# LayerNorm sums from the ScalarE accumulator in a six-pass graph kernel, and centring one tile later

## The chip, the core and the metric

The kernel runs on one core of a Trainium2 chip. The metric is the time of one execution on the device, in microseconds (us). Five engines run their own instruction streams and meet at semaphores: PE (TensorE, matmul), DVE (VectorE), ACT (ScalarE), POOL (GpSimd, here almost only a source of gathers) and SP (SyncE, a queue of plain transfers).

## The reference

Four graph layers stand one after the other over 100,000 nodes of 64 features, with 50,000 edges sorted by destination. Each is followed by a residual and a layer norm:

```
x = _layernorm(x + _L0_gnn_ref(...))   # two GCN convolutions
x = _layernorm(x + _L1_gnn_ref(...))   # one GCN convolution, leaky relu
x = _layernorm(x + _L2_gnn_ref(...))   # two rounds of messages and a GRU cell
x = _layernorm(x + _L3_gnn_ref(...))   # one GCN convolution, relu

def _layernorm(x, axis=-1, eps=1e-05):
    m = jnp.mean(x, axis=axis, keepdims=True)
    v = jnp.var(x, axis=axis, keepdims=True)
    return (x - m) / jnp.sqrt(v + eps)
```

So a norm needs, for each node, the sum of its 64 features and the sum of the squares of the 64 centred features.

## The kernel before, in words

The nodes are cut into 98 tiles of 1,024. A tile is 128 partitions by 8 nodes by 64 features, 128x512 in the rows. Six passes run over the 98 tiles, called l = 0 to 5 in the code: 0 and 1 are the two convolutions of the first layer, 2 is the second layer, 3 and 4 are the two gated rounds (`GRU = (3, 4)`), 5 is the last layer. Four of them end in a norm: `LN = (1, 2, 4, 5)`. Pass 4 is the second gated layer.

Every engine walks the tiles in a loop over `k in range(SLOTS)`, four tiles to an iteration, and its order within a tile is written out by hand. `tile_at(i, k, lag)` names a tile that lies `lag` steps behind, so one step of DVE serves several tiles at once. Each engine does its instructions strictly in the order of the code. Nothing else schedules.

A tile of an ungated pass (0, 1, 2, 5) goes: POOL issues five gathers into `rows` (L1649), up to four tiles ahead. DVE builds one-hot tables `oh` (L1874) and scales the tile's own nodes into `hs` (L2002). PE transposes `hs` and adds the gathered rows into `psA`, which gives the semaphore `combined`. ACT copies `psA` to `aT` (L1742). One tile later PE multiplies `aT` by the weights into `psB`. In pass 2 ACT also copies `psB` to `za` (L1748) for DVE. Two steps behind (`Z`) DVE makes `z`, the sum of residual and result (L2023 and L2026 in pass 2), and then centres it in `centre`.

A norm in these passes: `centre` sums `z` on DVE (L1881) and subtracts the mean into `xc` (L1883). ACT squares `xc` into `sq` in one instruction of 128x512 (L1691, `square`). A step later DVE sums the squares (L1891, `variance`). ACT takes the root (L1697, `deviation`). DVE takes the reciprocal and multiplies (L1937, L1946, `normalise`, lag `NORM`).

A tile of pass 4 goes: DVE scales the state into `pair_t` and builds six one-hot pieces (L1871). PE transposes the pair and gathers into `psB`. ACT copies `psB` to `bT` (two, L1713) and `psA` to `aT` (two, L1716). PE multiplies both by the gate weights into `psG`, in two halves g = 0 and 1. For each half ACT does a sigmoid into `rz` (L1724), DVE a product and a sum (L1967, L1972), ACT a tanh into `n_t` (L1729). Then DVE makes the new state in `new_state` (L1914, L1917, L1921, L1924, where `z` comes out), sums an older tile's squares into `v4` (L1891), normalises a still older one (L1946) and centres the tile at hand (L1881, L1883). Every fourth tile it also takes the inverse roots of four tiles together, in twelve short linked instructions (`inverse_roots`, from L1903).

## Time and profile before

| | |
|---|---|
| median of 3 runs | 5306.68 us (5306.2 to 5309.73) |
| profiled execution | 5307.36 us, of which its span is 5305.5 us |
| busy over the span | PE 88%, DVE 76%, ACT 28%, POOL 62% |

| pass | stretch looked at, us | PE busy | DVE busy | ACT busy | POOL busy |
|---|---|---|---|---|---|
| 0 | 560 to 1150 | 93% | 56% | 9% | 76% |
| 1 | 1200 to 1800 | 94% | 96% | 22% | 77% |
| 2 | 1900 to 2500 | 85% | 96% | 28% | 73% |
| 3 | 2600 to 3500 | 100% | 59% | 41% | 63% |
| 4 | 3600 to 4600 | 94% | 86% | 40% | 57% |
| 5 | 4700 to 5250 | 97% | 98% | 23% | 76% |

The passes have different limits, so the 88% and 76% of the first table say little. A change to the norm has to be read pass by pass, in time per tile: 98 tiles to a pass make 0.01 us a tile worth about 1 us. Matmuls are pipelined and the profile models their ends, so a busy PE is not a PE at its peak. The time from the launch to the first instruction and after the last, 1.9 us here, is in the time and not in the span.

### The profile page before, as it was taken

What the parts mean: (1) busy time and instruction counts of PE and PEld (TensorE: products, weight loads), DVE (VectorE), ACT (ScalarE), POOL (GpSimd) and SP (SyncE); (2) the same over time, 40 slices, a digit from 0 to 9 for tenths busy, and PEclk for the clock granted to TensorE, in tenths of its full rate; (3) what the DMA queues carried; (4) which work ended last, traced back from release to release, by engine and by line L of the source; (5) the groups of instructions that cost most, each with busy time, mean ns of one, the idle gap of its engine ahead of it and who ended that gap; (6) DMA issues with size and microseconds to landing.
All of it is one profiled execution on the core that took longest, in us unless ns stands there. A gap on an engine that the chain in (4) does not pass through costs nothing.

```text
span 5305.5 us, 89328 instructions
## 1 busy us (share of the span) xinstructions
PE 4682.6 (88%) x24939; PEld 3697.3 (70%) x24939; DVE 4033.5 (76%) x8734; ACT 1497.7 (28%) x3042; POOL 3312.2 (62%) x3261
## 2 busy tenths in 40 slices
PE   3675999989999788888799999989999999989998
PEld 3454667666666566666688888878777777757776
DVE  6554555549999899999655555557888888889999
ACT  1222000002222122222344444434334433312222
POOL 2332777767777677777566666636555555367776
PEclk9877999999999999999899999999999999989999
DMA  3554444434544433333333333323343333333333
GB/s 83 144 141 131 110 108 107 107 98 141 148 147 144 118 93 95 98 95 95 75 84 79 82 80 79 83 75 85 99 101 97 96 98 100 80 96 109 109 105 100
DMA packets 574806, 545.74 MB, mean 103 GB/s; under 512 B 342473, under 2 KB 343117, under 8 KB 574629
## 3 DMA queue, kind: packets, MB, share of 16 engines
q1 hardware_dynamic: 473958, 440.58, 27.4%
q0 software_dynamic: 100768, 104.32, 11.5%
q8 instruction: 24, 0.39, 0.0%
q14 instruction: 56, 0.45, 0.0%
HBM read 356.82 MB, written 187.77 MB: 103 GB/s over the span
## 4 chain that ended last, share of the span: by engine, by line
DVE 22%; PE 21%; issue 10%; POOL 9%; DVEq 2%; ACT 1%; DMA 1%; ACTq 0%; POOLq 0%; SPq 0%
POOL rows L1649 9%; PE psG L2121 7%; PE psG L2123 7%; PE psB L2107 4%; DVE oh L1874 3%; DVE st_t L1881 2%; DVE oh L1871 2%; PE psA L2100 2%; DVE d L1967 1%; DVE m L1917 1%; DVE d L1921 1%; DVE d L1914 1%; DVE z L2023 1%; DVE v L1891 1%; DVE out_w L1946 1%
## 5 line engine op out<-in xcount | busy, mean ns | idle before, releaser
L2149 PE MATMUL psA<-oh,rows 128*64 128x192 f32 (+9 forms) x7840 | 1648.3, 361 | 55.1 <-DMA rows<-xs,src_c 43.5
L2149 PEld LDWEIGHTS psA<-oh,rows 128*64 128x64 f32 (+1 forms) x7840 | 1200.2, 164 | 507.2 <-issue 112.0
L1649 POOL DMA_INDIRECT rows<-x,src_c x980 | 986.2, 1006 | 427.7 <-issue 296.5
L2121 PE MATMUL psG<-ra,aT 128*128 128x256 f32 x3136 | 959.7, 387 | 0.0
L2123 PE MATMUL psG<-rb,bT 83*128 83x256 f32 x3136 | 936.8, 379 | 0.0
L1649 POOL DMA_INDIRECT rows<-v,src_g x588 | 601.6, 1023 | 476.6 <-PE psB L2107 271.3
L1649 POOL DMA_INDIRECT rows<-x,src_g x588 | 598.0, 1017 | 380.4 <-PE psB L2107 188.2
L2121 PEld LDWEIGHTS psG<-ra,aT 128*128 128x128 f32 x3136 | 580.3, 190 | 128.7 <-issue 45.1
L2123 PEld LDWEIGHTS psG<-rb,bT 83*128 83x128 f32 x3136 | 595.7, 190 | 87.9
L1649 POOL DMA_INDIRECT rows<-h1s,src_c x490 | 490.4, 1001 | 164.5 <-issue 164.2
L1649 POOL DMA_INDIRECT rows<-xs,src_c x490 | 481.1, 982 | 162.1 <-issue 142.9
L1691 ACT ACTIVATE sq<-xc 128x512 f32<-128x512 f32 x392 | 245.3, 626 | 1151.5 <-DVE xc L1883 1151.5
L1967 DVE TENSOR_TENSOR d<-rz,psG 128x256 f32<-128x256 f32 x392 | 163.6, 417 | 449.4 <-ACT rz L1724 449.2
L1742 ACT COPY aT<-psA 128x512 f32<-128x512 f32 x392 | 229.9, 586 | 925.5 <-PE psA L2149 925.4
L1874 DVE TENSOR_SCALAR oh<-place,dst_c,s_dst 128x384 f32<-128x384 f32 (+4 forms) x980 | 472.4, 546 | 16.1 <-PE psA L2149 15.1
L1874 DVE TENSOR_SCALAR oh<-place,dst_c,norm_c 128x384 f32<-128x384 f32 (+4 forms) x980 | 461.0, 536 | 21.6 <-PE psA L2149 9.3
L2107 PE MATMUL psB<-oh,rows 128*64 128x168 f32 (+1 forms) x2352 | 405.1, 325 | 74.1 <-DVE oh L1871 60.2
L2139 PE MATMUL psA<-ident,hs 128*128 128x128 f32 x1568 | 252.4, 284 | 232.4 <-DVE hs L2002 230.0
L2165 PE MATMUL psB<-bw,aT 128*128 128x128 f32 x3136 | 454.1, 288 | 0.0
L2165 PEld LDWEIGHTS psB<-bw,aT 128*128 128x128 f32 x3136 | 379.4, 191 | 88.8 <-issue 88.8
L2107 PEld LDWEIGHTS psB<-oh,rows 128*64 128x64 f32 x2352 | 319.6, 143 | 130.3 <-DVE oh L1871 64.5
L2139 PEld LDWEIGHTS psA<-ident,hs 128*128 128x128 f32 x1568 | 170.7, 141 | 286.3 <-DVE hs L2002 158.3
(159 smaller groups left out, 5595.7 us busy)
## 6 DMA issues: line engine op xcount, KB each, us to landing
x<-out_w SPq DMA_DIRECT2D x196, 256.0 KB
hd<-x SPq DMA_DIRECT2D x196, 256.0 KB
x<-out_w SPq DMA_DIRECT2D x98, 260.0 KB
hd<-x SPq DMA_DIRECT2D x98, 260.0 KB
xs<-res_t SPq DMA_DIRECT2D x98, 256.0 KB, 6.5
hd<-xs SPq DMA_DIRECT2D x98, 256.0 KB
h1s<-out_w SPq DMA_DIRECT2D x98, 256.0 KB
hd<-h1s SPq DMA_DIRECT2D x98, 256.0 KB
```

Source lines behind the costliest of these rows:

```text
L1649: nc.gpsimd.indirect_dma_start(rows[r][:, k, D:D + w], None, layer_in[l], bass.IndirectOffsetOnAxis(ap=of[:, e:e + 1], axis=0)).then_inc(r ...
L1691: nc.scalar.activation(sq_t[a.q][:, :, :], xc_t[a.r][:, :, :], ACT.Square).then_inc(n_squared, 1)
L1742: nc.scalar.copy(aT[a.q][:, 0:512], psA[a.q][:, :]).then_inc(yT_set, 1)
L1871: ins = V.tensor_scalar(oh[a.q][:, c], place_n[:, c], dst_g[:, e], None, ALU.is_equal)
L1874: ins = V.tensor_scalar(one_hot_at(a.q, k), place[:, :, low:high], dst_c[:, e], scale[:, e], ALU.is_equal, ALU.mult)
L1967: V.tensor_tensor(d3_t[g][:, :, :], rz[u2.q][:, g * HN:(g + 1) * HN, 0:D], psG[g][:, :, 3 * D:GW], ALU.mult).then_inc(n_prod, 1)
L2107: ins = nc.tensor.matmul(psB[c][0:D, low - 512 * c:high - 512 * c], rows[a.r][:, e, D:2 * D], oh[a.q][:, low:high], start=True, stop=True)
L2121: nc.tensor.matmul(psG[g][:, j, :], aT[b.q][:, c], RA[r2][:, :], start=True, stop=False)
L2123: ins = nc.tensor.matmul(psG[g][:, j, :], bT[b.r][:, c], RB[r2][:, :], start=False, stop=True)
L2139: nc.tensor.matmul(psA[q][:, j * P:(j + 1) * P], hs[q][:, j * P:(j + 1) * P], ident[:, :], start=(j == 0), stop=False, is_transpose=True, ...
L2149: ins = nc.tensor.matmul(quarter(sums, e), row, one, start=False, stop=(e == KS - 1 and g == 1), skip_group_check=True)
L2165: ins = nc.tensor.matmul(psB[q][:, :].rearrange("p (g j d) -> p j g d", g=2, d=D)[:, j, :, :], aT[q][:, j * P:(j + 1) * P], BW[w][:, :].re ...
```

## The change

Three things are rewritten. In all four norm passes `square` becomes eight ACT instructions, one for each of a partition's eight nodes, each over 64 elements, with a second output that receives the sum of the 64 results. `variance` on DVE is gone, and what waited for its semaphore `n_var` now waits for `n_squared`. In pass 4 alone the sums of `z` also come from eight such ACT instructions (an identity, whose full result goes to `sq` and is not used), in place of the DVE reduction at the head of `centre`. And in pass 4 `centre` moves from the step that makes `z` to the next one (`GCENTRE`), and the norm with it from lag 6 to 7.

```diff
-        Z, VAR, NORM = 2, 3, 4
-        GSTATE, GVAR, GNORM = 2, 3, 6
+        Z, NORM = 2, 4
+        GSTATE, GCENTRE, GNORM = 2, 3, 7
...
-                late = {0: 2, 3: 0, 4: 4}.get(l, 2)
+                late = {0: 2, 3: 0, 4: 5}.get(l, 2)
...
                         act.wait_ge(n_centred, n + 1)
-                        if not a.early:
-                            act.wait_ge(n_var, n - 1)
-                        nc.scalar.activation(sq_t[a.q][:, :, :], xc_t[a.r][:, :, :], ACT.Square
-                                             ).then_inc(n_squared, 1)
+                        if l in GRU:
+                            out = v4[:, a.r * NPP:(a.r + 1) * NPP]
+                            if not peeled(a.step) or a.step:
+                                act.wait_ge(newton, NEWTON * a.step)
+                        else:
+                            out = st_t[a.q][:, 2, :]
+                        for j in range(NPP):
+                            ins = nc.scalar.activation(sq_t[a.q][:, j, :], xc_t[a.r][:, j, :], ACT.Square,
+                                                       accum_out=out[:, j:j + 1])
+                        ins.then_inc(n_squared, 1)
...
-                        act.wait_ge(n_var, ln_base(l) + a.no + 1)
+                        act.wait_ge(n_squared, ln_base(l) + a.no + 1)
...
-                                square(tile_at(i, k, GSTATE))
-                    pipeline(act, body, GSTATE if l in LN else 1)
+                                square(tile_at(i, k, GCENTRE))
+                                c = tile_at(i, k, GSTATE)
+                                if c.there:
+                                    n = ln_base(l) + c.no
+                                    act.wait_ge(z_ready, n + 1)
+                                    if not c.early:
+                                        act.wait_ge(n_centred, n - 1)
+                                    for j in range(NPP):
+                                        ins = nc.scalar.activation(sq_t[c.q][:, j, :], z_t[c.q][:, j, :],
+                                                                   ACT.Identity, accum_out=st_t[c.q][:, 0, j:j + 1])
+                                    ins.then_inc(n_sum, 1)
+                    pipeline(act, body, GCENTRE if l in LN else 1)
...
-                dve.wait_ge(z_ready, n + 1)
-                V.tensor_reduce(st[:, 0, :], z[:, :, :], AX.X, ALU.add).then_inc(n_sum, 1)
+                if l not in GRU:
+                    dve.wait_ge(z_ready, n + 1)
+                    V.tensor_reduce(st[:, 0, :], z[:, :, :], AX.X, ALU.add).then_inc(n_sum, 1)
+                if l in GRU and (not peeled(a.step) or a.step):
+                    dve.wait_ge(finished, TILES * l + a.no - 3)
                 dve.wait_ge(n_sum, n + 1)
...
-            def variance(l, a):
-                n = ln_base(l) + a.no
-                dve.wait_ge(n_squared, n + 1)
-                out = v4[:, a.r * NPP:(a.r + 1) * NPP] if l in GRU else st_t[a.q][:, 2, :]
-                V.tensor_reduce(out, sq_t[a.q][:, :, :], AX.X, ALU.add).then_inc(n_var, 1)
...
-                                b, c = tile_at(i, k, GVAR), tile_at(i, k, GNORM)
-                                if b.there:
-                                    variance(l, b)
+                                b, c = tile_at(i, k, GCENTRE), tile_at(i, k, GNORM)
...
                                 if c.there:
                                     normalise(l, c)
-                                if u2.there:
-                                    centre(l, u2)
+                                if b.there:
+                                    centre(l, b)
```

The order on ACT in pass 4, one tile's step from the copies to the end of the norm's share, is this before:

```order
L1713 COPY bT<-psB 64x8x64 x2
L1716 COPY aT<-psA 128x512 x2
L1724 ACTIVATE rz<-psG 128x512
L1729 ACTIVATE n_t<-d 128x256
L1724 ACTIVATE rz<-psG 128x512
L1729 ACTIVATE n_t<-d 128x256
L1691 ACTIVATE sq<-xc 128x512
```

and this after:

```order
L1719 COPY bT<-psB 64x8x64 x2
L1722 COPY aT<-psA 128x512 x2
L1730 ACTIVATE rz<-psG 128x512
L1735 ACTIVATE n_t<-d 128x256
L1730 ACTIVATE rz<-psG 128x512
L1735 ACTIVATE n_t<-d 128x256
L1696 ACTIVATE sq,v<-xc 128x64 x8
L1746 ACTIVATE sq,st_t<-z 128x64 x8
```

Sixteen small instructions now stand between the second tanh and the next tile's copies, where one large one stood. The order on DVE in pass 4, from the new state to the centring, is this before:

```order
L1914 TENSOR_TENSOR d<-hd,n_t 128x512
L1917 TENSOR_TENSOR m<-d,rz 128x512
L1921 TENSOR_TENSOR d<-m,n_t 128x512
L1924 TENSOR_TENSOR z<-d,res_t 128x512
L1891 TENSOR_REDUCE v<-sq 128x8
L1946 TENSOR_TENSOR out_w<-xc,y 128x512
L1881 TENSOR_REDUCE st_t<-z 128x8
L1883 SCALAR_TENSOR_TENSOR xc<-st_t,z 128x512
```

and this after:

```order
L1927 TENSOR_TENSOR d<-hd,n_t 128x512
L1930 TENSOR_TENSOR m<-d,rz 128x512
L1934 TENSOR_TENSOR d<-m,n_t 128x512
L1937 TENSOR_TENSOR z<-d,res_t 128x512
L1959 TENSOR_TENSOR out_w<-xc,y 128x512
L1902 SCALAR_TENSOR_TENSOR xc<-st_t,z 128x512
```

Both reductions are gone, and the last row now centres the tile of the step before. On ACT in pass 2 the square, the root and the two copies follow one another in this way before:

```order
L1691 ACTIVATE sq<-xc 128x512
L1697 ACTIVATE st_t<-st_t,eps 128x8
L1739 REGISTER_ALU
L1742 COPY aT<-psA 128x512
L1748 COPY za<-psB 128x512
```

and in this after:

```order
L1696 ACTIVATE sq,st_t<-xc 128x64 x8
L1703 ACTIVATE st_t<-st_t,eps 128x8
L1755 REGISTER_ALU
L1758 COPY aT<-psA 128x512
L1764 COPY za<-psB 128x512
```

The copy to `za`, for which DVE waits, keeps its place behind the norm's share, which is now eight instructions.

## Rows read from the trace of the kernel before

**Rows 1.** Busy time in passes 1 and 5: stretch, length, then PE, PEld, DVE, ACT, POOL.
```profile
1200.00:1800.00 600.00, 566.91 (x3035) 415.76 (x3034) 577.57 (x1190) 132.51 (x276) 460.12 (x460) 1.00 0.49 146
4700.00:5250.00 550.00, 531.37 (x2842) 389.43 (x2841) 539.25 (x1034) 126.01 (x259) 418.80 (x431) 1.00 0.39 108
```

**Rows 2.** POOL's gathers: pass 1 with what they waited for, then pass 5.
```profile
L1649 POOL DMA_INDIRECT rows<-h1s,src_c x460: 940/945/1167, 1199.7 to 1799.7; - x154
...
  issue: 139.9, 459
...
L1649 POOL DMA_INDIRECT rows<-x,src_c x431: 940/944/1165, 4699.3 to 5248.9; - x144
```

**Rows 3.** The chain that ended last, within 4800 to 5200 us (pass 5).
```profile
by line: POOL rows L1649 76.2%; issue 23.9%
```

**Rows 4.** Timeline of pass 1: start, length, engine, idle before.
```profile
1506.21 0.59 ACT L1742 COPY aT<-psA 128x512 f32<-128x512 f32 x1 [1.13 <-PE psA L2149]
```

**Rows 5.** Timeline of pass 2: one step of a tile on DVE and ACT.
```profile
2170.19 0.68 DVE L2002 TENSOR_TENSOR hs<-hd,s_big 128x512 f32<-128x512 f32 x1
2170.79 0.68 DVE L2023 SCALAR_TENSOR_TENSOR z<-za 128x512 f32<-128x512 f32 x1
...
2174.28 0.68 DVE L1891 TENSOR_REDUCE st_t<-sq 128x8 f32<-128x512 f32 x1
2174.47 0.63 ACT L1691 ACTIVATE sq<-xc 128x512 f32<-128x512 f32 x1 [3.88 <-DVE xc L1883]
2174.87 0.16 DVE L1863 TENSOR_TENSOR norm_c<-s_dst,rows 128x5 f32 x1
...
2177.28 0.59 ACT L1748 COPY za<-psB 128x512 f32<-128x512 f32 x1 [0.82 <-PE psB L2165]
2177.42 0.68 DVE L2002 TENSOR_TENSOR hs<-hd,s_big 128x512 f32<-128x512 f32 x1
```

**Rows 6.** Timeline of pass 4: one step of a tile on DVE and ACT.
```profile
4085.25 0.68 DVE L1946 TENSOR_TENSOR out_w<-xc,y 128x512 f32<-128x512 f32 x1
4085.84 0.68 DVE L1881 TENSOR_REDUCE st_t<-z 128x8 f32<-128x512 f32 x1
4086.56 0.69 DVE L1883 SCALAR_TENSOR_TENSOR xc<-st_t,z 128x512 f32<-128x512 f32 x1
...
4089.52 0.42 ACT L1729 ACTIVATE n_t<-d 128x256 f32<-128x256 f32 x1 [4.56 <-DVE d L1972]
4089.85 0.58 ACT L1724 ACTIVATE rz<-psG 128x512 f32<-128x512 f32 x1
...
4091.44 0.42 ACT L1729 ACTIVATE n_t<-d 128x256 f32<-128x256 f32 x1 [1.01 <-DVE d L1972]
4091.76 0.61 ACT L1691 ACTIVATE sq<-xc 128x512 f32<-128x512 f32 x1
...
4092.28 1.04 ACT L1713 COPY bT<-psB 64x512 f32<-64x512 f32 x2
...
4093.22 1.06 ACT L1716 COPY aT<-psA 128x512 f32<-128x512 f32 x2
```

**Rows 7.** Timeline of pass 4 on DVE: ends of the step with the inverse roots.
```profile
4071.53 0.68 DVE L1891 TENSOR_REDUCE v<-sq 128x8 f32<-128x512 f32 x1
...
4075.26 0.69 DVE L1946 TENSOR_TENSOR out_w<-xc,y 128x512 f32<-128x512 f32 x1
```

**Rows 8.** One instruction's first and last start: L1967, two a tile (pass 4); L1929 (pass 3).
```profile
L1967 DVE TENSOR_TENSOR d<-rz,psG x147: 400/418/423, 3707.5 to 4499.0; 128x256 f32<-128x256 f32 x147
...
L1929 DVE TENSOR_TENSOR out_w<-m,n_t x98: 691/692/693, 2601.6 to 3557.6; 128x512 f32<-128x512 f32 x98
```

**Rows 9.** Groups of instructions on ACT by size: busy us, mean ns, idle before.
```profile
L1691 ACT ACTIVATE sq<-xc 128x512 f32<-128x512 f32 x392 | 245.3, 626 | 1151.5 <-DVE xc L1883 1151.5
...
L1729 ACT ACTIVATE n_t<-d 128x256 f32<-128x256 f32 x392 | 163.4, 417 | 724.7 <-DVE d L1972 724.7
...
L1675 ACT ACTIVATE root<-dg 128x8 f32<-128x8 f32 x98 | 20.0, 204 | 0.0
```

More of the change, by code:

```diff
@@ L1425, in build @@
         z_copied, z_acted, z_ready = own("z_copied"), own("z_acted"), own("z_ready")
-        n_sum, n_centred, n_squared, n_var = own("n_sum"), own("n_centred"), own("n_squared"), own("n_var")
+        n_sum, n_centred, n_squared = own("n_sum"), own("n_centred"), own("n_squared")
         n_std, n_rstd, newton = own("n_std"), own("n_rstd"), own("newton")
@@ L1978, in body @@
                             if l in LN:
-                                b, c = tile_at(i, k, GVAR), tile_at(i, k, GNORM)
-                                if b.there:
-                                    variance(l, b)
+                                b, c = tile_at(i, k, GCENTRE), tile_at(i, k, GNORM)
                                 group = Tile(i - 1, 0)
                                 if k == GNORM - SLOTS and group.there:
-                                    dve.wait_ge(n_var, ln_base(l) + (min(TILES, group.no + SLOTS) if peeled(i)
+                                    dve.wait_ge(n_squared, ln_base(l) + (min(TILES, group.no + SLOTS) if peeled(i)
                                                                      else group.no + SLOTS))
@@ L1994, in body @@
                         for k in range(SLOTS):
-                            a, z, b, c = (tile_at(i, k, lag) for lag in (0, Z, VAR, NORM))
+                            a, z, c = (tile_at(i, k, lag) for lag in (0, Z, NORM))
                             if a.there:
@@ L2034, in body @@
                                 centre(l, z)
-                            if l and b.there:
-                                variance(l, b)
                     pipeline(dve, body, NORM if l else Z)
```

## The prediction

> **What bounds the kernel now.** I read the busy times by pass first, then the gathers, then one step of the timeline in passes 2 and 4. The norm runs in passes 1, 2, 4 and 5, and each has its own limit.
>
> Passes 1 and 5 look bound by DVE: it is busy 577.57 of 600 us and 539.25 of 550 [rows 1]. But POOL waits for no engine there. In pass 1 all 459 pauses before its gathers, 139.9 us, are "issue" [rows 2]. Start to start, pass 1 needs 600.0 us / 459 x 5 = 6.54 us a tile and pass 5 549.6 / 430 x 5 = 6.39 [rows 2]. The chain of pass 5 consists of POOL alone [rows 3]. POOL may run four tiles ahead and never gets there. So POOL's gathers set the pace of 1 and 5, and DVE, though nearly full, follows.
>
> Pass 2 is slower: one step, from one `hs` to the next, takes 2177.42 - 2170.19 = 7.23 us [rows 5]. DVE goes through it without a pause worth naming, so DVE bounds pass 2.
>
> Pass 4 takes (4499.0 - 3707.5) / 73 = 10.84 us a tile, while pass 3, with the same matmuls and no norm, takes (3557.6 - 2601.6) / 97 = 9.86 [rows 8]. ACT waits 4.56 us for DVE before the first tanh of a tile [rows 6]. The ring is DVE's order plus the trips to ACT between the halves. Once in four tiles it also holds the inverse roots. From the sum of squares to the normalising it is then 4075.26 - 4071.53 = 3.73 us [rows 7], against the 0.59 from 2174.28 to 2174.87 that such a reduction holds its successor back [rows 5], so 3.14 more. An ordinary step of pass 4 is thus 10.84 - 3.14 / 4 = 10.06.
>
> **The price of a small ACT instruction** is what all else depends on, and no instruction of this trace writes an accumulator. Call it x, start to start, for one of the eight. The length grows by (626 - 417) / 256 = 0.82 ns an element [rows 9]. From its start to the next one's, the 512-element square takes 4092.28 - 4091.76 = 0.52 us and the 256-element tanh 4089.85 - 4089.52 = 0.33 [rows 6]. Less their elements (0.42 and 0.21), 0.10 to 0.12 is fixed. So 64 elements cost 0.05 + 0.11 = 0.16 if the accumulator comes free. That is the lower bound. If writing the sum out is one more pass through the engine, with no elements to speak of, it adds one more fixed part: 0.25 to 0.27. If that pass runs to its end, it costs a whole 8-element instruction, 0.204 [rows 9]: 0.36 beside an overlapped piece. If nothing overlaps, 0.417 - 192 x 0.82 ns = 0.26 for the piece and 0.204 for the pass make 0.46, the upper bound. I take x = 0.25, since the overlap of 0.1 us is what ACT's rows show wherever its next instruction is ready.
>
> The Trainium skill (VectorE: DVE Perf Modes, the section on the TRN2 errata) speaks against the change: on ScalarE an instruction from SBUF to SBUF pays 224 cycles at 1.2 GHz beside its elements, and tiles should have 512 or more. By it a piece costs 0.24 us, and with a second instruction of that cost for the accumulator (0.19) x would be an estimated 0.43 and the sum some 5600 us. The rows agree with its table as a length (0.61 for 512) but not as a distance, which is 0.52.
>
> **The change part by part.** Pass 2: DVE loses the sum of squares, 0.59 a step [rows 5], which leaves 6.64. Two other rings then appear. The first runs through PE: from the start of `hs` to the end of `za` it is 2177.87 - 2170.19 = 7.68, and from `z` to the next `hs` 2177.42 - 2170.79 = 6.63, less 0.59. Both together serve two tiles: 6.86 a tile. The second is new. `za` stands on ACT behind the squares. From `z` to the square is 2174.47 - 2170.79 = 3.68 [rows 5]. Then come 8x, the root (about 0.2), the copy to `aT` (0.47, half of 4093.22 - 4092.28 [rows 6]), `za` (0.59) and 0.05 to hand over. That is 4.99 + 8x = 6.99 with x = 0.25. It ends last: (6.99 - 7.23) x 98 = -23.5 us.
>
> Pass 4: DVE's ordinary step loses 0.59 and the sum of `z`, 0.72 (4085.84 to 4086.56 in [rows 6]), and centring now waits for the normalising right ahead of it, +0.12 (0.72 with such a wait against 0.60 without [rows 6]). That leaves 10.06 - 1.19 = 8.87, and 12.0 in the step with the roots. ACT's ring, which had 4.56 us to spare, grows: copies 0.94 + 0.94, sigmoid to tanh 1.59, tanh to sigmoid 0.33, again 1.59, tanh to the squares 0.32 [rows 6], together 5.71, and now 16x where one square was: 9.71 with x = 0.25. PE needs 9.86 on the mean of four. Four steps take 12.0 + 3 x 9.71 = 41.1, or 10.28 a tile, over PE's 9.86: (10.28 - 10.84) x 98 = -55 us. Behind the sixteen pieces on ACT are the copies of the next tile, for which PE's next transposes wait; while ACT's ring is near PE's, they are in time. SP's store of pass 4 moves from 4 tiles behind to 5 because the norm does. It still follows the state load of the same step, and no transfer is added.
>
> Passes 1 and 5: the 0.59 that DVE loses is hidden by POOL's pace, so I price it at nothing. Without that cover it would be 0.59 x 98 = 58 us in each. ACT's `aT` copy waits 1.13 us for PE now [rows 4], and the eight squares delay it by about 8x - 0.52 = 1.5. Its reader comes after the next tile's matmuls, most of a tile later, so nothing follows. POOL's single gathers last from 0.94 to 1.17 us [rows 2]; if they meet DVE's work at other moments, a pass can move by 0.1 us a tile, 10 us either way.
>
> The ends: the last tile of each norm has eight pieces where a square and a reduction stood, and in pass 4 one step more: about +4 in all.
>
> Sum against the profiled execution: 5307.4 (a span of 5305.5 and 1.9 around it, 0.7 above the median of the runs) - 23.5 - 55 + 4 = 5233 us.
>
> **The rivals.**
> - *The pieces cost more* (x = 0.36). Then pass 2 is 4.99 + 2.88 = 7.87 (+63), ACT's ring in pass 4 is 11.47 and four steps are 46.4 (11.6 a tile, +75), the ends +8: 5453 us. It decides from x = 0.29 on, where pass 2's loss and pass 4's gain cancel. For it: no row shows the second output. Against it: the overlap of neighbouring ACT instructions in rows 6.
> - *Nothing overlaps* (x = 0.46). Pass 2 becomes 8.67 (+141), pass 4 13.07 (+219), the ends +12: 5679 us. Against it stands the same overlap. The table of the Trainium skill named above, read as distances, comes nearest to this case.
> - *The accumulator is free* (x = 0.16). Pass 2 stops at the ring through PE, 6.86 (-36), pass 4 at PE's 9.86 (-96): 5175 us.
> - *DVE bounds passes 1 and 5 as well.* With its 96 and 98% [rows 1] and a cheap x it would give 58 in each beside the free case: some 5060 us. Against it: POOL, which waits for nobody [rows 2, 3].
>
> **How the numbers follow.** My forecast (x from 0.22 to 0.28) has a chance of 0.58; x near 0.36 0.20; near 0.46 0.09; free 0.09; DVE everywhere 0.04. Each 0.01 us in x is some 20 us of time, so the likeliest case alone spans 5180 to 5300. For 8 in 10 the range takes in the free case and x = 0.36: 5160 to 5465. It leaves out the slowest case and the fastest. Faster by over 0.2% (some 11 us, about what a measurement of this kernel can tell): the forecast, the free case and DVE everywhere make 0.71, less 0.05 for a ring longer than I read it: 0.66. Within 0.2%: 0.04. Slower: 0.30.
>
> **What would show it.** The groups on ACT give x directly: eight starts from the first square to the next instruction. Passes 1 and 5 should keep their distance of gathers within 0.1 us a tile. In pass 2 a wait of DVE's `z` for `za` should appear, and the step be near 6.99. In pass 4 ACT's wait of 4.56 before the first tanh should shrink to the product and sum themselves, with short steps near 9.7 and one in four near 12. I would be wrong if x exceeds 0.29, or if ACT's longer share holds up PE's transposes in pass 4, which would show as PE waiting for `aT`.

## The result, and the profile after

The changed kernel takes 5227.62 us (median of 4 runs, 5219.81 to 5233.36), the kernel before 5308.20 (4 runs, 5306.20 to 5309.76). The ratio is 0.9847, with a 95% interval of 0.983 to 0.9864: 81 us faster. The forecast was 5233, with a range of 5160 to 5465. The profiled execution took 5233.36 us (a span of 5231.2), the one of before 5307.36: 74 us less, where the sum said 74.5. The sum comes within a microsecond of that execution, but two of its terms, pass 4 and passes 1 and 5, do not hold. The rows by pass show it.

**The price x.** The groups on ACT, with busy us, mean ns and the idle time before:

```profile
L1696 ACT ACTIVATE sq<-xc 128x64 f32<-128x64 f32 x3136 | 753.9, 241 | 1081.8 <-DVE xc L1902 1081.8
...
L1696 ACT ACTIVATION_READ_ACCUMULATOR sq<-xc 128x1 f32 x3136 | 585.2, 187 | 0.0
```

They answer to L1691 in [rows 9]. One line of code has become two instructions: the piece, and a second that reads the accumulator out. The timeline of pass 2 (start, length, engine, idle before) gives their distance, and the ring that they stand in:

```profile
2175.46 0.69 DVE L2034 SCALAR_TENSOR_TENSOR z<-za 128x512 f32<-128x512 f32 x1 [0.23 <-ACT za L1764]
...
2179.07 0.26 ACT L1696 ACTIVATE sq<-xc 128x64 f32<-128x64 f32 x1 [3.64 <-DVE xc L1902]
2179.23 0.19 ACT L1696 ACTIVATION_READ_ACCUMULATOR sq<-xc 128x1 f32 x1
...
2179.32 0.24 ACT L1696 ACTIVATE sq<-xc 128x64 f32<-128x64 f32 x1
...
2180.99 0.29 ACT L1703 ACTIVATE st_t<-st_t,eps 128x8 f32<-128x8 f32 x1
2181.18 0.56 ACT L1758 COPY aT<-psA 128x512 f32<-128x512 f32 x1
2181.53 0.68 DVE L2013 TENSOR_TENSOR hs<-hd,s_big 128x512 f32<-128x512 f32 x1
2181.65 0.58 ACT L1764 COPY za<-psB 128x512 f32<-128x512 f32 x1
2182.26 0.69 DVE L2034 SCALAR_TENSOR_TENSOR z<-za 128x512 f32<-128x512 f32 x1
```

Eight pieces take 2180.99 - 2179.07 = 1.92 us, so x = 0.24. From there the root, `aT` and `za` follow without a pause, and `z` starts as `za` ends: the ring of the forecast, with 4.99 + 8 x 0.24 = 6.91 us. In this step `hs` ends on DVE at the same moment (2181.53 + 0.68). A wait of `z` for `za` shows in one step of four: 15 times in 2000 to 2400 us, 0.23 us each. Against [rows 5], where `za` waited 0.82 us for PE, it now waits for nothing but its turn on ACT.

The length of a step over the pass, from the first and last `hs` (duration min/median/max, then first and last start):

```profile
L2013 DVE TENSOR_TENSOR hs<-hd,s_big x65: 675/679/681, 1952.7 to 2396.4; 128x512 f32<-128x512 f32 x65
```

(2396.4 - 1952.7) / 64 = 6.93 us.

**Pass 4.** The first product of a tile on DVE, one cycle of four steps in the timeline:

```profile
4059.46 0.40 DVE L1980 TENSOR_TENSOR d<-rz,psG 128x256 f32<-128x256 f32 x1
...
4069.00 0.42 DVE L1980 TENSOR_TENSOR d<-rz,psG 128x256 f32<-128x256 f32 x1 [0.39 <-ACT rz L1730]
...
4078.57 0.42 DVE L1980 TENSOR_TENSOR d<-rz,psG 128x256 f32<-128x256 f32 x1 [0.32 <-ACT rz L1730]
...
4088.14 0.42 DVE L1980 TENSOR_TENSOR d<-rz,psG 128x256 f32<-128x256 f32 x1 [0.39 <-ACT rz L1730]
...
4099.90 0.40 DVE L1980 TENSOR_TENSOR d<-rz,psG 128x256 f32<-128x256 f32 x1
```

Three steps of 9.54, 9.57 and 9.57, in which DVE waits for ACT's sigmoid, and one of 11.76 with the inverse roots, in which it doesn't: 10.11 on the mean, against 10.84 from [rows 8]. ACT's wait before the first tanh of a tile, 4.56 us in [rows 6], has shrunk as forecast:

```profile
4079.55 0.42 ACT L1735 ACTIVATE n_t<-d 128x256 f32<-128x256 f32 x1 [1.01 <-DVE d L1985]
```

**Passes 1 and 5.** POOL's gathers (count, shortest/median/longest in ns, first and last start), what they waited for, and who waited for them. Pass 1:

```profile
L1649 POOL DMA_INDIRECT rows<-h1s,src_c x470: 940/944/1726, 1199.5 to 1798.9; - x157
...
  issue: 143.3, 470
...
  PE psA L2158: 33.5, 82
```

Pass 5:

```profile
L1649 POOL DMA_INDIRECT rows<-x,src_c x340: 940/945/1726, 4699.5 to 5149.0; - x170
...
  issue: 103.6, 340
...
  PE psA L2158: 42.5, 68
```

Pass 1 is at 599.4 / 469 x 5 = 6.39 us a tile, pass 5 at 449.5 / 339 x 5 = 6.63. POOL still waits for no engine, and the chain of pass 5 is still POOL's:

```profile
by line: POOL rows L1649 77.0%; issue 23.1%
```

So what bounds the pass is as in [rows 2, 3], yet its pace is not. The longest gather has gone from 1.17 to 1.73 us, and now PE waits for rows, 42.5 us in 68 waits. POOL's busy time shows the same on the mean: in pass 5 a gather went from 418.80 / 431 = 0.972 us [rows 1] to 346.62 / 340 = 1.019, in pass 1 from 460.12 / 460 = 1.000 to 456.92 / 470 = 0.972, and five such gathers make a tile.

Pass 2, counted by gathers in the same stretch, first of before, then of after:

```profile
L1649 POOL DMA_INDIRECT rows<-x,src_c x386: 938/1017/1337, 1900.0 to 2449.3; - x193
```

```profile
L1649 POOL DMA_INDIRECT rows<-x,src_c x397: 940/1027/1373, 1900.0 to 2449.1; - x199
...
  issue: 121.0, 397
```

That is 7.13 and 6.93 us a tile. (The 7.23 of [rows 5] is a step of the settled pass; its beginning was quicker.)

| pass | before, us a tile | after | times 98 | forecast |
|---|---|---|---|---|
| 1 | 6.54 | 6.39 | -15 | 0 (10 either way) |
| 2 | 7.13 | 6.93 | -20 | -23.5 |
| 4 | 10.84 | 10.11 | -72 | -55 |
| 5 | 6.39 | 6.63 | +24 | 0 (10 either way) |

Together -83, and the executions differ by -74: some +9 lie at the ends and where passes meet, for which +4 was set. Pass 5 is slower by more than twice what was allowed for, and passes 1 and 4 make up for it. Where the expectations below say 6.65 for pass 5, the count starts at 4650 us and not at 4700.

### The profile page after: what moved, and what is told of

Same layout as the page of the kernel before. It is cut to its first block, busy times and chain, and to the rows that moved or that the text cites. A ratio compares the mean times of both kernels' runs of the same rounds, so it can differ in the third digit from the quotient of the medians.

```text
span 5231.2 us, 96146 instructions
## 1 busy us (share of the span) xinstructions
PE 4626.7 (88%) x24939; PEld 3675.8 (70%) x24939; DVE 3745.1 (72%) x8244; ACT 2176.7 (42%) x10490; POOL 3367.2 (64%) x3261
## 4 chain that ended last, share of the span: by engine, by line
PE 21%; ACT 14%; DVE 12%; POOL 10%; issue 8%; DVEq 1%; DMA 1%; ACTq 0%; POOLq 0%; SPq 0%
POOL rows L1649 10%; PE psG L2130 7%; PE psG L2132 7%; ACT sq L1696 5%; PE psB L2116 4%; ACT sq L1746 2%; PE psA L2109 2%; ACT rz L1730 2%; DVE d L1980 1%; DVE d L1985 1%; DVE st_t L1898 1%; DVE z L2034 1%; ACT aT L1722 1%; ACT bT L1719 1%; DVE xc L1902 1%
## 5 line engine op out<-in xcount | busy, mean ns | idle before, releaser
L1649 POOL DMA_INDIRECT rows<-x,src_c x980 | 1029.1, 1050 | 393.2 <-issue 321.4
L1696 ACT ACTIVATE sq<-xc 128x64 f32<-128x64 f32 x3136 | 753.9, 241 | 1081.8 <-DVE xc L1902 1081.8
L1649 POOL DMA_INDIRECT rows<-v,src_g x588 | 624.8, 1063 | 388.1 <-PE psB L2116 182.2
L1696 ACT ACTIVATION_READ_ACCUMULATOR sq<-xc 128x1 f32 x3136 | 585.2, 187 | 0.0
L1649 POOL DMA_INDIRECT rows<-h1s,src_c x490 | 477.0, 973 | 162.8 <-issue 162.5
L1890 DVE TENSOR_SCALAR oh<-place,dst_c,s_dst 128x384 f32<-128x384 f32 (+4 forms) x980 | 459.3, 534 | 15.8 <-PE psA L2158 14.8
L2116 PE MATMUL psB<-oh,rows 128*64 128x168 f32 (+1 forms) x2352 | 387.6, 315 | 31.8 <-DVE oh L1887 17.9
```

The lines of the kernel that those rows point to most:

```text
L1649: nc.gpsimd.indirect_dma_start(rows[r][:, k, D:D + w], None, layer_in[l], bass.IndirectOffsetOnAxis(ap=of[:, e:e + 1], axis=0)).then_inc(r ...
L1696: ins = nc.scalar.activation(sq_t[a.q][:, j, :], xc_t[a.r][:, j, :], ACT.Square, accum_out=out[:, j:j + 1])
L1890: ins = V.tensor_scalar(one_hot_at(a.q, k), place[:, :, low:high], dst_c[:, e], scale[:, e], ALU.is_equal, ALU.mult)
L2116: ins = nc.tensor.matmul(psB[c][0:D, low - 512 * c:high - 512 * c], rows[a.r][:, e, D:2 * D], oh[a.q][:, low:high], start=True, stop=True)
```

## The experiments

What had to be explained is pass 5. Two theories: ACT's eight pieces hold something up there; or the lighter DVE puts its work at other moments against the gathers, and the gathers last longer for it. The rest tests the price x, the rings and the roots. Each comparison is with the kernel before on the same chip; its median was 5306 to 5307 us each time.

**Pass 5 as before, the rest changed**

```diff
+        OLD = (5,)
...
+                        if l in OLD:
+                            nc.scalar.activation(sq_t[a.q][:, :, :], xc_t[a.r][:, :, :], ACT.Square
+                                                 ).then_inc(n_squared, 1)
+                            return
...
+                            if l in OLD and b.there:
+                                variance(l, b)
```

> Pass 5 alone has its old norm again (one square on ACT, the sum of squares on DVE); passes 1, 2 and 4 keep the new one. In the changed kernel pass 5 takes 6.65 us a tile against 6.39 before. If the new norm in pass 5 itself is the cause, by whatever way, pass 5 returns to 6.39 and the whole to 5228 - 0.26 x 98 = 5202 us (5195 to 5210). If pass 5 is slow for what the passes ahead of it leave behind, it stays at 6.65 and the whole at 5228.

5202.23 us (5201.35 to 5214.14), ratio 0.9809 (0.9793 to 0.9826), 25 below the changed kernel. Pass 5:

```profile
L1654 POOL DMA_INDIRECT rows<-x,src_c x353: 941/947/1174, 4699.4 to 5149.8; - x177
```

450.4 / 352 x 5 = 6.40 us a tile. So the loss comes with pass 5's own new norm, and not from the passes ahead of it.

**The pieces stay, and DVE gets a sum back that nobody uses**

```diff
+            def spare_sum(l, a):
+                dve.wait_ge(n_squared, ln_base(l) + a.no + 1)
+                V.tensor_reduce(st_t[a.q][:, 4, :], xc_t[a.r][:, :, :], AX.X, ALU.add)
...
+                            if l == 5 and b.there:
+                                spare_sum(l, b)
```

> All of the change, and in pass 5 DVE also keeps a reduction of the old size in the old place, whose result nothing uses. Theory A (phase): POOL's gathers get longer because the lighter DVE meets them with its one-hots at other moments; with DVE's old order back, pass 5 returns to about 6.39 us a tile and the whole to some 5202. Theory B (pieces): the sixteen more ACT instructions a tile slow POOL or PE by themselves; then pass 5 stays at 6.65 or more and the whole at 5228.

5210.10 us (5204.15 to 5212.33), ratio 0.9815 (0.9799 to 0.9831).

```profile
L1649 POOL DMA_INDIRECT rows<-x,src_c x353: 941/947/1168, 4699.5 to 5149.7; - x177
```

6.40 us a tile with all eight pieces on ACT. More work on DVE made the pass quicker; the pieces are not the cause. (The whole is 8 us above the kernel before this one and above the 5202 expected, though pass 5 has the same pace; the runs of either spread over 8 to 13 us.)

**One square of 512 and no sum at all in pass 5**

```diff
+                        if l == 5:
+                            nc.scalar.activation(sq_t[a.q][:, :, :], xc_t[a.r][:, :, :], ACT.Square
+                                                 ).then_inc(n_squared, 1)
+                            return
```

The last norm's root is then taken of one square a node.

> All of the change, but in pass 5 ACT squares a tile in one instruction again and nobody sums the squares (the root is taken of one square a node, so the sum over the features is left out of the last norm). DVE is as light as in the changed kernel and the small pieces are gone. Theory A (phase): pass 5 stays near 6.65 us a tile, the whole near 5228. Theory B (pieces): pass 5 returns to 6.39, the whole to some 5202.

5223.44 us (5216.79 to 5229.61), ratio 0.9846 (0.9829 to 0.9862).

```profile
L1649 POOL DMA_INDIRECT rows<-x,src_c x343: 940/947/1735, 4699.0 to 5149.9; - x172
```

6.59 us a tile: the loss without the pieces. What brings it is the sum that DVE no longer does.

**Only pass 4 changed**

The code is that of the first experiment, with one line otherwise:

```diff
+        OLD = (1, 2, 5)
```

> Only pass 4 has the new norm; passes 1, 2 and 5 have the old one. If the passes are separate, passes 1, 2 and 5 take what they took before and pass 4 some 66 us less, as in the changed kernel: 5308 - 66 = 5242 us (5235 to 5250). If the gain of pass 4 depended on the others, it would lie outside that.

5247.04 us (5244.51 to 5250.36), ratio 0.9885 (0.9868 to 0.9901). By itself the new pass 4 is worth 59.7 us, and the time lies in the range expected. Its last pass did not run quite as before:

```profile
L1654 POOL DMA_INDIRECT rows<-x,src_c x350: 940/947/1461, 4699.6 to 5149.7; - x175
```

450.1 / 349 x 5 = 6.45, with code that makes 6.39 elsewhere. Pass 5 depends on how it is entered, too.

**Dearer pieces in passes 2 and 4**

```diff
+                                                       bias=nought[:, 0:1] if l in (2, 4) else 0.0,
...
-                                                                   ACT.Identity, accum_out=st_t[c.q][:, 0, j:j + 1])
+                                                                   ACT.Identity, bias=nought[:, 0:1],
+                                                                   accum_out=st_t[c.q][:, 0, j:j + 1])
```

> The changed kernel, but in passes 2 and 4 (the second norm and the second gated layer's sums) each small accumulating instruction of ScalarE takes its bias from a column of zeros instead of a constant 0; the result is the same. Ring theory (in passes 2 and 4 the price x of a small piece, 0.24 us from start to start, sets the step through ScalarE's ring): the nearest pair of rows puts a bias from memory at some 0.09 us on an instruction, so x goes to about 0.33; pass 2's step becomes 4.99 + 8 x 0.33 = 7.63 (from 6.93, +69 us over its 98 steps), pass 4's three plain steps 5.71 + 16 x 0.33 = 10.99 and its mean with the roots' step 11.24 (from 10.11, +111 us): 5408 us, slower than the kernel before by 100, and pass 5 unchanged. If the bias costs nothing from start to start, or the pieces lie beside other work: 5228 us. Bounds in between follow 180 us per 0.09.

5405.37 us (5402.92 to 5408.78), ratio 1.0186 (1.0169 to 1.0203): the same change, at x = 0.33, is 99 us slower than the kernel before. The piece and `hs` of pass 2:

```profile
L1697 ACT ACTIVATE sq<-xc,nought 128x64 f32<-128x64 f32 x1568 | 521.3, 333 | 363.3 <-DVE xc L1906 363.3
```

```profile
L2017 DVE TENSOR_TENSOR hs<-hd,s_big x59: 676/680/687, 1951.6 to 2396.2; 128x512 f32<-128x512 f32 x59
```

333 - 241 = 92 ns more a piece. Pass 2's step is 444.6 / 58 = 7.67 us (7.63 expected). Pass 4's steps:

```profile
4102.00 0.42 DVE L1984 TENSOR_TENSOR d<-rz,psG 128x256 f32<-128x256 f32 x1 [0.30 <-ACT rz L1732]
...
4113.05 0.42 DVE L1984 TENSOR_TENSOR d<-rz,psG 128x256 f32<-128x256 f32 x1 [0.35 <-ACT rz L1732]
...
4135.88 0.41 DVE L1984 TENSOR_TENSOR d<-rz,psG 128x256 f32<-128x256 f32 x1
```

11.05 for a plain step (10.99 expected); the last row, 22.83 after the second, closes a plain step, taken as 11.05 too, and the step with the roots, which leaves 11.78 for that. So ACT's rings set these steps, and the break-even lies between 0.24 and 0.33.

**In pass 5 hs ahead of the one-hots**

```diff
-                                one_hot(l, a)
+                                if l == 5:
+                                    dve.wait_ge(combined, TILES * l + a.no - 1)
+                                else:
+                                    one_hot(l, a)
...
+                                if l == 5:
+                                    one_hot(l, a)
```

> The changed kernel, but in pass 5 VectorE scales the outgoing rows (hs) before it builds the one-hots of the next tile, and not after; the same instructions. Theory of the moment (a gather of GpSimd's lasts longer or not by where VectorE's one-hots fall against it, and the lost 29 us of pass 5 come from where the lighter VectorE now puts them): the pace of pass 5 leaves 6.65 us a tile, most likely for 6.4 to 6.5, and the whole is at 5203 to 5215 us; it could also get worse, to 6.8 (5243). Theory of the load (what counts is how much VectorE or ScalarE does in a tile): the pace stays at 6.65 and the time at 5228, within 5.

5234.66 us (5231.06 to 5240.14), ratio 0.9864 (0.9848 to 0.988).

```profile
L1649 POOL DMA_INDIRECT rows<-x,src_c x332: 940/1020/1459, 4699.8 to 5148.9; - x166
```

449.1 / 331 x 5 = 6.78 us a tile, and the median gather lasts 1.02 us where it lasted 0.945. The same instructions at another moment change the gathers, which speaks against load alone. It is weak evidence by itself: the time is only 7 us above the changed kernel's, with runs that overlap, and the next two kernels show that pass 5 moves by 0.1 us a tile unedited. The likelier direction was guessed wrong.

**Two Newton rounds in the inverse roots, not three**

```diff
-NEWTON = 12
+NEWTON = 9
...
-                for _ in range(3):
+                for _ in range(2):
```

> The changed kernel with two Newton rounds in the inverse root in place of three (nine linked small operations instead of twelve), so the norm's factor is less exact. Theory (in pass 4 one step in four holds the inverse roots and is set by VectorE, 10.76 us where the other three are 9.89): three linked operations of about 0.23 us less bring that step towards 10.1, pass 4's mean from 10.11 to 9.94, and the time to about 5211 us. Rival (all four steps are set by ScalarE's ring or by TensorE, and VectorE's roots lie beside them): no change, 5228 within 5. In passes 1, 2 and 5 the roots lie beside other work on either theory.

5204.87 us (5202.76 to 5205.81), ratio 0.9809 (0.9793 to 0.9826): 23 us less than the changed kernel. The step with the roots, from one first product to the next:

```profile
4081.22 0.42 DVE L1980 TENSOR_TENSOR d<-rz,psG 128x256 f32<-128x256 f32 x1 [0.39 <-ACT rz L1730]
...
4092.46 0.41 DVE L1980 TENSOR_TENSOR d<-rz,psG 128x256 f32<-128x256 f32 x1
```

11.24 us against 11.76 (the 10.76 and 9.89 of the expectation were misread; the steps are 11.76 and 9.56), which is 0.13 a tile or 13 us of the 23. DVE sets that step and ACT the others. Most of the other 10 lie in pass 5, whose code had not changed:

```profile
L1649 POOL DMA_INDIRECT rows<-x,src_c x346: 940/944/1724, 4699.6 to 5149.8; - x173
```

450.2 / 345 x 5 = 6.52 us a tile, 0.11 less than in the changed kernel.

**Pass 2's squares taken a tile later**

```diff
-                            elif l:
+                            if l == 2:
+                                square(tile_at(i, k, 2))
+                            elif l:
                                 square(a)
+                            if l:
                                 deviation(tile_at(i, k, 2))
```

> The changed kernel, but in pass 2 ScalarE takes the squares of the tile before instead of the new one (squares of tile n-2, its deviation behind them), so the copy za of the next product no longer stands behind the new tile's squares. Theory (pass 2's step of 6.93 us is the ring through VectorE's z, the eight squares, za and TensorE): the eight pieces leave the ring and the next bound shows, TensorE and its waits at about 6.86: 5221 us. If pass 2 is set by ScalarE's whole work or by VectorE instead, it stays at 6.93 (5228); if the later root makes the outgoing rows late, up to 7.2 (5255).

5219.24 us (5208.55 to 5226.03), ratio 0.9841 (0.9825 to 0.9858). Pass 2 has not moved:

```profile
L2016 DVE TENSOR_TENSOR hs<-hd,s_big x65: 674/678/682, 1954.6 to 2398.2; 128x512 f32<-128x512 f32 x65
```

443.6 / 64 = 6.93 again, with the squares out of the ring. The chain of 2000 to 2400 us, shares by line, of the changed kernel and then of this one:

```profile
by line: issue 20.9%; ACT sq L1696 20.5%; DVE st_t L1898 10.0%; DVE z L2034 10.0%; DVE xc L1902 7.7%; ACT za L1764 6.3%; DVE oh L1890 5.9%; ACT aT L1758 4.0%; DVE z L2037 3.0%; DVE st_t L1950 2.7%; DVE hs L2013 2.2%; ACT st_t L1703 2.1%; DV
```

```profile
by line: PE psA L2161 29.8%; issue 14.3%; DVE oh L1893 12.6%; PE psB L2177 8.0%; DVE z L2037 5.1%; DVE st_t L1901 5.0%; PE psA L2151 4.7%; DVE hs L2016 4.4%; ACT za L1764 4.3%; DVE z L2040 2.8%; PE psB L2174 2.3%; DVEq L1893 1.3%; DVE norm_
```

The squares have left the chain and PE and the one-hots have come in, at the same length. Two rings, and POOL's gathers, which now wait for nobody in this pass either (the 397 "issue" pauses above; in the kernel before they waited 42.7 us for PE in 2000 to 2400), end within 0.1 us of each other. Which of them alone would set 6.93 stays open. Pass 5, not edited here, ran otherwise in this execution:

```profile
L1649 POOL DMA_INDIRECT rows<-x,src_c x346: 940/944/1725, 4699.8 to 5150.0; - x173
```

450.2 / 345 x 5 = 6.52, where the same code made 6.63 in the execution above.

**No two-tile instruction in pass 5, and then no one-hots either**

Three DVE instructions of a tile of 128x512, `hs`, `xc` and `out_w`, take two inputs from SBUF, and are called two-tile here. Each becomes a sum; `xc` and `hs` are shown, `out_w` is replaced in the same way.

```diff
+                if l == 5:
+                    V.tensor_reduce(spare[:, a.q, 0, :], z[:, :, :], AX.X, ALU.add).then_inc(n_centred, 1)
+                    return
...
+                                if l == 5:
+                                    V.tensor_reduce(spare[:, a.q, 2, :], h, AX.X, ALU.add).then_inc(hs_set, 1)
```

The second kernel has this beside the edits of the first:

```diff
+                        if l == 5:
+                            ins = V.tensor_reduce(spare[:, a.q, 3 + k, :], place[:, :, low:high], AX.X, ALU.add)
```

> The changed kernel, but in pass 5 the three VectorE instructions of a tile that read two full tiles from SBUF (hs, xc and out_w) are sums over a tile of the same 512 elements instead, into a spare column: same order, same signals, about the same length, and pass 5's output is left out by it. Theory of the shared way (a gather of GpSimd's that starts while VectorE runs one of these, or a one-hot, lasts longer until that instruction ends; sums and instructions that read PSUM cost it nothing): only the one-hots are left to lengthen gathers, by some 0.1 us a tile if they fall anywhere, so pass 5 goes from 6.65 to about 6.34 us a tile and the time to 5198 (5188 to 5208). Rival (gathers are lengthened by traffic of transfers, or by how busy VectorE is): pass 5 stays at 6.65 and the time at 5228.

> As the kernel without the three two-tile instructions, and in pass 5 the five one-hots of a tile are sums over the same elements too; more of pass 5's output is left out. Theory of the shared way: no gather of pass 5 is longer than 0.95 us any more, its pace is 5 x (0.944 + 0.305) = 6.245 us a tile, and the time 5188, within 6 (if TensorE is not the bound before that). Rival: 6.65 and 5228 as in the changed kernel; if only the two-tile instructions count, the same as the kernel that keeps the one-hots.

5212.26 us (5210.07 to 5214.70), ratio 0.9823 (0.9806 to 0.9839), for the first; 5184.54 (5181.40 to 5189.44), ratio 0.9771 (0.9755 to 0.9788), for the second. Their gathers in pass 5:

```profile
L1650 POOL DMA_INDIRECT rows<-x,src_c x347: 940/944/1246, 4699.3 to 5148.9; - x174
```

```profile
L1650 POOL DMA_INDIRECT rows<-x,src_c x361: 940/944/954, 4700.0 to 5149.4; - x181
```

With sums in the place of everything, no gather is longer than 0.954 us and the pace is 449.4 / 360 x 5 = 6.24, on the 6.245 expected. With the one-hots it is 6.50, not 6.34, and the time lies above the 5188 to 5208 expected: one-hots cost 0.26 us a tile where they fall here.

The traces show it gather by gather. Here the gathers of 4700 to 5150 us are sorted by what DVE was running when they started (count, mean, longest in us):

| kernel | a one-hot | `hs`, `xc` or `out_w` | anything else, or nothing |
|---|---|---|---|
| before | 141, 1.013, 1.165 | none | 211, 0.947, 1.002 |
| changed | 107, 1.041, 1.726 | 112, 1.085, 1.462 | 120, 0.944, 0.953 |
| changed, with the unused sum | 140, 1.015, 1.168 | none | 212, 0.948, 0.982 |
| only pass 4 changed | 139, 1.024, 1.172 | 18, 1.084, 1.461, all before 4780 us | 192, 0.947, 0.982 |
| no two-tile instruction | 138, 1.071, 1.246 | none | 208, 0.944, 0.974 |

With a sum in DVE's order the pass settles so that no gather starts in one of the three two-tile instructions; the kernel with only pass 4 changed took until 4780 us for it, which is its 6.45. In the changed kernel a third of the gathers start there: of the 0.39 us a tile between 6.24 and 6.63, 0.23 lie in these and 0.15 in the one-hots. This settles what slows pass 5: gathers that start in such an instruction can be lengthened, by up to 0.8 us, and those that start in a sum last 1.002 at most.

**The two gains together**

> Two things that each made the changed kernel faster, together: pass 5 keeps the square and the sum of squares of before, and the inverse roots of pass 4 take two Newton rounds, not three (its factor is less exact by some 5e-6). If they are separate, as their stages say, pass 5 is at 6.39 us a tile (-26 against the changed kernel's profile) and pass 4 at 9.87 (-13): 5188 us, within 6. If pass 4's gain only showed because pass 5 had come to run well in that kernel: 5202.

5188.35 us (5185.16 to 5190.68), ratio 0.9778 (0.9761 to 0.9794). Both edits are shown above, pass 5's norm as before and two Newton rounds. Stage by stage they add up to the 5188 expected; the 25 and 23 us of the two runs do not, as some 10 of the 23 lay in pass 5, which is now at its old pace in any case. Of the kernels that write the whole output this is the fastest, 39 us below the changed one, though its inverse roots are one Newton round less exact.

**The one-hots' constant read from PSUM**

```diff
+            def place_of(l):
+                return flatG[0][:, :].rearrange("p (j n) -> p j n", n=P) if l in (1, 2, 5) else place
...
-                        ins = V.tensor_scalar(one_hot_at(a.q, k), place[:, :, low:high], dst_c[:, e], scale[:, e],
+                        ins = V.tensor_scalar(one_hot_at(a.q, k), place_of(l)[:, :, low:high], dst_c[:, e], scale[:, e],
```

> The changed kernel with two Newton rounds in pass 4, and with a copy of place, the constant from which the one-hots are compared, in PSUM for passes 1, 2 and 5 (the norm and the reference's result are all there). Theory of the shared way, with the one-hots' share of it by what they read: from PSUM they lengthen no gather; only hs, xc and out_w are left, so pass 5 goes from 6.65 to about 6.38 us a tile (0.27 of the 0.41 over 6.245 was the one-hots'), pass 1 from 6.40 to about 6.3; pass 2 keeps its ring at 6.93, pass 4 is at 9.87: 5228 - 27 - 10 - 14 = 5177 us, between 5165 and 5190. Rival (one-hots hold gathers up wherever they read from): only pass 4 gains, 5205 to 5215. If they take longer from PSUM, VectorE is later in passes 1, 2 and 5 by the difference of five instructions, at 0.06 us each 0.3 us a tile in pass 2 (5205).

5355.47 us (5352.91 to 5356.35), ratio 1.0089 (1.0072 to 1.0106): a miss on every theory. The one-hots of the changed kernel and of this one (busy us, mean ns, all five of a tile together):

```profile
L1890 DVE TENSOR_SCALAR oh<-place,dst_c,norm_c 128x448 f32<-128x448 f32 x302 | 137.3, 521 | 0.0
```

```profile
L1893 DVE TENSOR_SCALAR oh<-psG,dst_c,norm_c 128x224 f32<-128x224 f32 x301 | 200.2, 730 | 0.0
```

They take 0.21 us more apiece, 1.05 a tile. Pass 1 went from 6.40 to 6.82 us a tile (1200 to 1750 us), pass 2 from 6.93 to 7.92, and pass 5 stayed at 6.64: 42 + 96 + 1 us, less 13 for the roots, are 126 of the 128 by which this kernel is slower than the changed one. DVE is busy 531.0 of 550 us in pass 1 against 485.0, so it is likely the bound there, which no run shows. In pass 2, where PE was busy 373.1 of 450 us, its granted clock was also lower, 0.93 on the mean of its levels of 1.2 and 2.4 GHz against 1.00 in the changed kernel, so not all of the 96 need be the one-hots'.

Whether one-hots that read PSUM leave gathers alone can be read all the same, from the gathers' lengths. Pass 5 on DVE and POOL:

```profile
5003.02 3.33 DVE L1893 TENSOR_SCALAR oh<-psG,dst_c,norm_c 128x384 f32<-128x384 f32 x5
...
5004.22 0.94 POOL L1649 DMA_INDIRECT rows<-x,src_c  x1 [0.30 <-issue]
5005.47 0.94 POOL L1649 DMA_INDIRECT rows<-x,src_c  x1 [0.30 <-PE psA L2164]
...
5007.80 0.69 DVE L1962 TENSOR_TENSOR out_w<-xc,st_t 128x512 f32<-128x512 f32 x1
...
5008.07 1.24 POOL L1649 DMA_INDIRECT rows<-x,src_c  x1 [0.30 <-issue]
```

Two gathers start among the one-hots and last 0.94, one starts in `out_w` and lasts 1.24. Sorted as above, 136 start in a one-hot and none lasts over 0.947 us; 196 start in `hs`, `xc` or `out_w`, with a mean of 1.082. So one-hots that read PSUM do not lengthen a gather. The pace gains nothing by it, because the gathers now start in the other three.

## Why the prediction was right in its sum, and where it was wrong

**The price of a piece: right.** 0.24 measured, 0.25 taken; at 0.33 it is a loss, as the dearer pieces showed. The step "one more pass through the engine, with no elements to speak of, adds one more fixed part" is what the trace has: the read of the accumulator is 187 ns long and 0.09 us from start to start (2179.32 - 2179.23). The Trainium skill (ScalarE: Activation LUTs, the section on what ACT_TABLE_LOAD costs) gives an ACTIVATE without pointer operands 186 ns and 0.833 ns an element, 93 ns more for a pointer, and an overlap of 93 ns with its neighbour. By it a piece lasts an estimated 0.24 us; the trace agrees with 241 ns, and with 92 ns for the pointer.

**Pass 2: right in its result, not alone in its cause.** The ring through `za` is there, with the wait of `z` for `za` that was to appear, though in one step of four only, and the step is 6.93 for 6.99. But PE's ring, put at 6.86, is as long within what was measured: without the squares in the ring nothing is gained.

**Pass 4: right, undersized.** Plain steps 9.56 for 9.71, which is 16 x 0.01; the step with the roots 11.76 for 12.0; -72 for -55 us. ACT sets three steps and DVE the fourth, as the two experiments on them showed.

**Passes 1 and 5: wrong.** The step that failed is "the 0.59 that DVE loses is hidden by POOL's pace, so I price it at nothing", with "10 either way". POOL's pace was taken for a property of POOL. It is 6.24 us a tile when nothing meets it, and what it loses above that is decided by DVE: 0.15 in the arrangement of before, 0.39 in the new one. The forecast named gathers that "meet DVE's work at other moments", but sized it by single gathers of up to 1.17 us, and 1.73 was possible. One such gather in the timeline of pass 5 after:

```profile
4757.36 0.94 POOL L1649 DMA_INDIRECT rows<-x,src_c  x1 [0.30 <-issue]
...
4758.18 2.19 DVE L1890 TENSOR_SCALAR oh<-place,dst_c,norm_c 128x384 f32<-128x384 f32 x5
...
4760.07 1.72 POOL L1649 DMA_INDIRECT rows<-x,src_c  x1 [0.30 <-issue]
...
4760.29 0.68 DVE L2013 TENSOR_TENSOR hs<-hd,s_big 128x512 f32<-128x512 f32 x1
...
4761.80 0.69 DVE L2040 SCALAR_TENSOR_TENSOR z<-psB,hd 128x512 f32<-128x512 f32 x1 [0.83 <-PE psB L2174]
```

The gather of 4760.07 starts in the last one-hot. `hs` follows on DVE until 4760.97, and the gather ends 0.82 us behind that, at 4761.79. An undisturbed one lasts 0.94. It looks as if it stood still from about 0.12 us after its start until DVE let go. The Trainium skill (SBUF — State Buffer, the section on two separate sides) says that VectorE and GpSimd share a pair of ports, held for a whole instruction by whichever starts first if the VectorE instruction uses both of its ports or has two SBUF inputs, and names descriptors written by GpSimd among what can then be blocked. The row fits that; the ports themselves are in no trace, so this part of the cause is argued. The Trainium skill (the same page, the section on who interferes with whom) infers that a `tensor_tensor` leaves descriptor writing alone; here `hs` is such an instruction, and the gather ends 0.82 us after it; gathers that start in `out_w`, another one, last up to 1.46 us. For these gathers the measurement decides otherwise.

With the sum of squares in its order, DVE had almost no idle time in pass 5 [rows 1], and no gather of the stretch sorted above started in `hs`, `xc` or `out_w`. Without it DVE waits for PE before each `z` (64.6 us in 68 waits), so its place follows from when the last rows came, and that from how long the gathers were. The runs show that the place matters and that a sum of that length keeps it; that this loop is why it wanders is argued, not shown.

That the net came out within a microsecond is luck: pass 1 gave 15 us and pass 4 17 more than was set down, and pass 5 lost 24, the ends 5 and pass 2 3 or 4. In pass 1, too, it is the gathers' length that changed, from 1.000 to 0.972 us on the mean; with its old norm back, in the kernel with only pass 4 changed, pass 1 is at 6.54 us a tile again.

## What to carry to other kernels

An engine that waits for nobody can still be slowed by another one: before pricing removed work at nothing because a queue sets the pace, look at the spread of that queue's instruction lengths, and at what runs beside the long ones. A unit of work that is moved in small pieces is worth the distance of the pieces in the rings that they join, not their busy time; here 0.09 us a piece turned a gain of 81 us into a loss of 99. Where removing work makes a pass slower, put idle work of the same length back before looking for a cause in what was added.

## What the runs showed of the hardware that was not expected

- A sum by ACT's accumulator is two instructions: 241 ns for the 64 elements and 187 ns for the read, together 0.24 us from start to start.
- POOL's gathers of 0.94 us lasted up to 1.73 when they started in a DVE one-hot that reads SBUF, up to 1.46 when they started in `hs`, `xc` or `out_w`, never above 0.954 in pass 5 where all of these were sums, and never above 0.947 there when they started in a one-hot that reads PSUM.
- The same code of pass 5 ran at 6.63 us a tile in the changed kernel and at 6.52 in two kernels edited elsewhere, and the runs of the changed kernel spread over 13.6 us where those of the kernel before spread over 3.6.
- DVE's one-hots take 521 ns with their constant in SBUF and 730 with it in PSUM, on the mean of a tile's five. The Trainium skill (VectorE: DVE Perf Modes, the section on why PSUM operands drop a tier) says that one operand in PSUM puts fp32 back to the plain rate; the trace agrees with those two numbers.
